# Two attention layers on eight cores: no zeroed rows, split loads, and projections moved into the first pass

### Which function is being tuned?

```python
# layer 0, x: (2, 64, 96, 96) as (b, c, n), n = 9216, 32 inner channels
theta, phi, g = proj(Wt, bt), proj(Wp, bp), proj(Wg, bg)
att = softmax(einsum('bcn,bcm->bnm', theta, phi), axis=-1)
x = einsum('bnm,bcm->bcn', att, g) projected by Wo, + bo + x
# layer 1, 8 query/key channels, 64 value channels
attn = softmax(einsum('bnd,bdm->bnm', q, k), axis=-2)
out = einsum('bcm,bnm->bcn', v, attn) + x
```

### What was edited?

The first layer's matmuls contract over the 96 (second pass: 98) rows in use, the second layer's scores over 32, and the zeroings go; the two rows of ones are written within the first pass. The weights are ordered anew and arrive in two transfers: 386 columns first on SyncE's queue, the rest on ScalarE's, and the parts of x alternate between the two queues. Six projections stay ahead of the first pass; the sums and differences of blocks 2 to 8 are made within it, in the way of the late blocks of `th` and `ph`, with four buffers `raw` in place of two. The first 40 units take eight tiles by one column part, then the same tiles by the next part, and so on; from the ninth tile on a tile's five units follow each other as before. Nine warming matmuls become twelve.

```diff
@@ -24,16 +24,19 @@
 P3 = 3 * D
 
 
-W_T, W_P, W_QK = 0, 2 * P3, 4 * P3
+W_BT, W_BP = 0, 1
+W_T = 2
+W_P = W_T + 2 * P3
+W_FIRST = W_P + 2 * P3
+W_QK = W_FIRST
 W_G = W_QK + 4 * D
 W_V = W_G + 2 * D
 W_O = W_V + 2 * C
 W_BG = W_O + 4 * C
 W_BV = W_BG + D
-W_BT = W_BV + C
-W_BP, W_BQK, W_BO = W_BT + 1, W_BT + 2, W_BT + 3
-W_LOW, W_BLOW = W_BT + 4, W_BT + 5
-W_COLS = W_BT + 6
+W_BQK = W_BV + C
+W_BO, W_LOW, W_BLOW = W_BQK + 1, W_BQK + 2, W_BQK + 3
+W_COLS = W_BQK + 4
 
 
 def attention_kernel(nc, x, wpack, out):
@@ -54,6 +57,7 @@
     A_AT = [2 * sum(AW[:u]) for u in range(AU)]
     A_UNITS = T * AU
     A_LEAD = 3
+    RAW = 4
     assert 2 * sum(AW) == H and max(AW) <= BANK
 
 
@@ -143,7 +147,7 @@
             nmT = sb("nmT", [TT, THIRDS, 2, 128], F32R, l0)
             with ExitStack() as pass_a:
                 absd = sb("absd", [128, AU, 2, BANK], F32, pass_a)
-                raw = sb("raw", [P3, 2, BANK], F32, pass_a)
+                raw = sb("raw", [P3, RAW, BANK], F32, pass_a)
             with ExitStack() as pass_b:
                 p0 = sb("p0", [128, P_SLOTS, UW], F32, pass_b)
                 psum_p = sb("psum_p", [128, 2, 2, 4, QW], F32, pass_b)
@@ -162,9 +166,10 @@
         ps = ctx.enter_context(nc.psum_tensor("ps", [128, 8, BANK], F32))
 
         warm_zero = sem("warm_zero")
-        w_in, x_in = sem("w_in"), [sem(f"x_in{k}") for k in range(PARTS)]
+        w_in, w_rest_in = sem("w_in"), sem("w_rest_in")
+        x_in = [sem(f"x_in{k}") for k in range(PARTS)]
         id_zero, ident_done, ones_done, w_half_done = sem("id_zero"), sem("ident_done"), sem("ones_done"), sem("w_half_done")
-        rest_zero, ones_rows = sem("rest_zero"), sem("ones_rows")
+        ones_rows = sem("ones_rows")
         proj_mm, proj_hi, proj_lo = sem("proj_mm"), sem("proj_hi"), sem("proj_lo")
         d_mm, d_read, s_mm, s_max = sem("d_mm"), sem("d_read"), sem("s_mm"), sem("s_max")
         late_hi, late_lo, g_done = sem("late_hi"), sem("late_lo"), sem("g_done")
@@ -173,7 +178,7 @@
         st_mm, p_exp, p_summed, p_used = sem("st_mm"), sem("p_exp"), sem("p_summed"), sem("p_used")
         y_copied, z_mm, z_copied, z_inv, y_done = (sem(n) for n in ("y_copied", "z_mm", "z_copied", "z_inv", "y_done"))
         wo_mm, x1_done = sem("wo_mm"), sem("x1_done")
-        q_zero, qk_mm, qk_hi_done, qk_done, k_in = (sem(n) for n in ("q_zero", "qk_mm", "qk_hi_done", "qk_done", "k_in"))
+        qk_mm, qk_hi_done, qk_done, k_in = (sem(n) for n in ("qk_mm", "qk_hi_done", "qk_done", "k_in"))
         q_in = [sem(f"q_in{k}") for k in range(X_SETS)]
         v_mm, v_out, v_done, last_vw_done = (sem(n) for n in ("v_mm", "v_out", "v_done", "last_vw_done"))
         t_mm, t_max, t_exp = sem("t_mm"), sem("t_max"), sem("t_exp")
@@ -182,12 +187,13 @@
         result_out = sem("result_out")
 
 
-        jobs = [(name, c) for c in range(CH) for name in ("sum", "diff")]
-        jobs[4:4] = [("theta", 0), ("theta", 1)]
+        FIRST_CHUNKS = 2
+        FIRST_TILES = FIRST_CHUNKS * BANK // 128
+        jobs = [("sum", 0), ("diff", 0), ("theta", 0), ("sum", 1), ("diff", 1), ("theta", 1)]
 
         def job_bank(k):
 
-            return (k - len(jobs)) % 8
+            return k + 2
 
 
 
@@ -196,10 +202,15 @@
         GT = 3
         BLOCK_UNITS = BANK // 128 * AU
         AT_UNIT = {}
+
+        for c in range(FIRST_CHUNKS, CH):
+            at = FIRST_TILES * (c // 2 - 1) + 3 * (c % 2)
+            AT_UNIT[at] = ("psum", c)
+            AT_UNIT[at + 1] = ("pdiff", c)
         for k in range(2, BLOCKS):
-            AT_UNIT[BLOCK_UNITS * (k - 2) + 13] = ("theta", k)
+            AT_UNIT[BLOCK_UNITS * (k - 2) + (13 if k > 2 else 29)] = ("theta", k)
         for k in range(BLOCKS):
-            AT_UNIT[BLOCK_UNITS * k + 3] = ("phi", k)
+            AT_UNIT[BLOCK_UNITS * k + 3 if k > 1 else 34 + 3 * k] = ("phi", k)
         for k in range(THIRDS - 1):
             AT_UNIT[AU * TT * (k + 1) + 18] = ("maxima", k)
         free = [BLOCK_UNITS * k + 18 for k in range(BLOCKS) if BLOCK_UNITS * k + 18 not in AT_UNIT]
@@ -217,7 +228,15 @@
             issued += len(ahead)
             A_ORDER += [("sum", g)] + ([AT_UNIT[g]] if since == 0 else []) + [("diff", k) for k in ahead]
         RING = [item for item in A_ORDER if item[0] != "sum"]
-        LATE = [item for item in RING if item[0] in ("theta", "phi")]
+        LATE = [item for item in RING if item[0] in ("theta", "phi", "psum", "pdiff")]
+
+        def a_unit(g):
+            return (g % FIRST_TILES, g // FIRST_TILES) if g < FIRST_TILES * AU else divmod(g, AU)
+
+
+        def psd_items(u):
+            last = -(-(A_AT[u] + 2 * AW[u]) // BANK) - 1
+            return LATE.index(("pdiff", last)) + 1 if last >= FIRST_CHUNKS else 0
 
         stacks = {"theta": (th, W_T, 1, W_BT), "phi": (ph, W_P, 2, W_BP)}
 
@@ -232,9 +251,9 @@
             return x_sb[:, k % CH * BANK:(k % CH + 1) * BANK]
 
         def split_target(name, c):
-            if name in ("sum", "diff"):
-                at = int(name == "diff") * H + c * BANK
-                return psd[0:P3, at:at + BANK], 2, W_BP if name == "sum" else None
+            if name in ("sum", "diff", "psum", "pdiff"):
+                at = int(name in ("diff", "pdiff")) * H + c * BANK
+                return psd[0:P3, at:at + BANK], 2, W_BP if name in ("sum", "psum") else None
             dst, _, lo, bias = stacks[name]
             return dst[0:P3, c * BANK:(c + 1) * BANK], lo, bias
 
@@ -263,8 +282,8 @@
 
         @block.sync
         def _(sp):
-            sp.dma_start(w[:, :], wpack).then_inc(w_in, 16)
-            for k in range(PARTS):
+            sp.dma_start(w[:, 0:W_FIRST], wpack[:, 0:W_FIRST]).then_inc(w_in, 16)
+            for k in range(0, PARTS, 2):
                 sp.dma_start(x_sb[:, k * PW:(k + 1) * PW], x[:, k * PW:(k + 1) * PW]).then_inc(x_in[k], 16)
 
 
@@ -285,7 +304,6 @@
                 return sp.dma_start(dst[0:D, h * H + at:h * H + end].bitcast(F32),
                                     qk[D * group:D * group + D, at:end].bitcast(F32))
 
-            sp.wait_ge(q_zero, 1)
             for k in range(X_SETS):
                 sp.wait_ge(qk_done, 4 * (k + 1))
                 move(psd, 0, k * X_SET, (k + 1) * X_SET).then_inc(q_in[k], 16)
@@ -307,29 +325,25 @@
         def _(pe):
 
             pe.wait_ge(warm_zero, 1)
-            for _ in range(9):
+            for _ in range(12):
                 nc.tensor.matmul(ps[:, 7, 0:128], warm[:, :], warm[:, :], start=True, stop=True)
 
 
             pe.wait_ge(w_in, 16)
             pe.wait_ge(w_half_done, 4)
             for k, (name, c) in enumerate(jobs):
-                if k >= 8:
-                    pe.wait_ge(proj_lo, k - 7)
                 if name == "sum":
                     pe.wait_ge(x_in[c], 16)
                 lhs = w_half[:, int(name == "diff"), :] if name in ("sum", "diff") else stack_weights(name, c)
                 nc.tensor.matmul(ps[0:P3, job_bank(k), :], lhs, block_of_x(c), start=True, stop=True).then_inc(proj_mm, 1)
 
 
-            pe.wait_ge(rest_zero, 2)
-
             def half_unit(k, g, banks):
-                t, u = divmod(g, AU)
+                t, u = a_unit(g)
                 for c in range(2):
                     col = A_AT[u] + c * AW[u]
-                    mm = nc.tensor.matmul(banks[:, c, 0:AW[u]], th[:, t * 128:(t + 1) * 128],
-                                          psd[:, k * H + col:k * H + col + AW[u]], start=True, stop=True)
+                    mm = nc.tensor.matmul(banks[:, c, 0:AW[u]], th[0:P3, t * 128:(t + 1) * 128],
+                                          psd[0:P3, k * H + col:k * H + col + AW[u]], start=True, stop=True)
                 return mm
 
             for n, (name, k) in enumerate(A_ORDER):
@@ -345,9 +359,12 @@
                 if name == "diff":
                     if k % BLOCK_UNITS == 0 and k >= 2 * BLOCK_UNITS:
                         pe.wait_ge(late_lo, LATE.index(("theta", k // BLOCK_UNITS)) + 1)
-                    if k < 2:
-
-                        pe.wait_ge(proj_lo, len(jobs) - (0 if k else 4))
+                    if k == 0:
+                        pe.wait_ge(proj_lo, len(jobs) - 1)
+                    elif k == 1:
+                        pe.wait_ge(proj_lo, len(jobs))
+                    elif k < FIRST_TILES * AU and k % FIRST_TILES == 0:
+                        pe.wait_ge(late_lo, psd_items(k // FIRST_TILES))
                     mm = half_unit(1, k, banks)
                 elif name == "maxima":
                     pe.wait_ge(ident_done, 1)
@@ -355,13 +372,16 @@
                     nc.tensor.transpose(banks[0:TT, 0, 0:128], nmh[:, k * TT:(k + 1) * TT].bitcast(F32), ident[:, :])
                     mm = nc.tensor.transpose(banks[0:TT, 0, 128:256], nml[:, k * TT:(k + 1) * TT], ident[:, :])
                 elif name == "g":
+                    pe.wait_ge(w_rest_in, 16)
                     for t in range(GT):
                         mm = nc.tensor.matmul(banks[:, 0, t * 2 * D:(t + 1) * 2 * D],
```

(58 more changed lines are left out.)

### What did one profiled run look like?

The page is one execution under the profiler, slowest core; times in us unless marked ns, Lnnn a source line. Parts: engine busy times, 40 slices in busy tenths (PEclk is TensorE's granted clock), DMA queues, the critical chain, the costliest instruction groups (busy, mean ns, idle before and its releaser), DMA issues.

```text
span 2024.1 us, 27509 instructions; the slowest of 8 cores (2014.2 to 2024.1 us)
## 1 busy us (share of the span) xinstructions
PE 1836.7 (91%) x10236; PEld 868.1 (43%) x10236; DVE 1904.6 (94%) x2181; ACT 1764.0 (87%) x2261; POOL 228.8 (11%) x369
## 2 busy tenths in 40 slices
PE   5999999989999999999999998888888888888887
PEld 2666666654444444444444444333333333333333
DVE  7999999999999899998999988999999999999998
ACT  3988888878888888888888878999999999999998
POOL 6111111120000000000000002111111111111111
PEclk7999999989999999999999999999999999999999
DMA  2000000000000000000000002000000000000000
GB/s 57 1 1 1 1 1 1 1 1 1 1 1 1 1 1 1 1 1 1 1 1 1 1 1 47 1 0 1 0 1 1 0 1 1 1 1 1 0 1 12
DMA packets 2655, 7.69 MB, mean 4 GB/s; under 512 B 424, under 2 KB 696, under 8 KB 2456
## 3 DMA queue, kind: packets, MB, share of 16 engines
q1 hardware_dynamic: 2520, 5.93, 1.2%
HBM read 2.90 MB, written 0.59 MB: 2 GB/s over the span
## 4 chain that ended last, share of the span: by engine, by line
DVE 29%; PE 14%; ACT 5%; issue 4%; DVEq 0%; ACTq 0%
DVE stat L755 27%; PE ps L382 6%; PE ps L391 6%; ACT ps L665 4%; ACT p_third L665 1%; PE ps L482 1%; DVE stat L787 1%; DVE stat L793 1%; DVE stat L829 1%; PE ps L396 0%; PE ps L467 0%; PE ps L423 0%; PE ps L527 0%; DVE z_sb L724 0%; PE ps L456 0%
## 5 line engine op out<-in xcount | busy, mean ns | idle before, releaser
L755 DVE TENSOR_REDUCE stat<-ps 128x1 f32<-128x1024 f32 x648 | 747.2, 1215 | 11.3 <-PE ps L482 11.2
L612 ACT ACTIVATE p<-ps 128x1536 f32<-128x1536 f32 x432 | 627.7, 1454 | 127.4 <-PE ps L382 127.4
L743 DVE TENSOR_TENSOR psum_p<-p,psum_p 128x1536 f32<-128x1536 f32 (+1 forms) x426 | 672.7, 1622 | 60.3 <-ACT p L612 47.5
L482 PE MATMUL ps<-psd,th 128*128 128x512 f32 x1296 | 471.4, 448 | 140.1 <-ACT ps L665 63.1
L665 ACT ACTIVATE ps<-ps,stat 128x1024 f32<-128x1024 f32 x432 | 470.2, 1088 | 17.5 <-DVE stat L755 17.5
L382 PE MATMUL ps<-th,ph 128*128 128x512 f32 x1296 | 416.6, 430 | 1.4 <-DVE part L712 1.4
L712 DVE CUSTOM_DVE_ANT_1 absd<-ps,absd 128x920 f32<-128x920 f32 (+1 forms) x360 | 381.7, 1115 | 12.1 <-PE ps L331 10.9
L331 PE MATMUL ps<-psd,th 128*128 128x460 f32 (+1 forms) x1440 | 377.1, 400 | 1.5 <-DVE part L712 0.7
L391 PE MATMUL ps<-p,gT 128*32 128x384 f32 x3456 | 368.4, 499 | 3.4 <-ACT z_sb L597 3.4
L482 PEld LDWEIGHTS ps<-psd,th 128*128 128x128 f32 x1296 | 195.4, 189 | 397.3 <-ACT ps L665 229.7
L570 ACT ACTIVATE absd<-ps 128x920 f32<-128x920 f32 (+1 forms) x360 | 322.7, 940 | 26.5 <-PE ps L331 12.6
(11 more groups left out here) (86 smaller groups left out, 651.8 us busy)
## 6 DMA issues: line engine op xcount, KB each, us to landing
x_sb<-x SPq DMA_DIRECT2D x9, 256.0 KB, 8.6
psd<-qk SPq DMA_DIRECT2D x6, 192.0 KB, 2.9
th<-qk SPq DMA_DIRECT2D x1, 576.0 KB, 6.7
w<-wpack SPq DMA_DIRECT2D x1, 531.0 KB, 6.1
out<-x_sb SPq DMA_DIRECT2D x2, 256.0 KB, 2.0
th<-qk SPq DMA_DIRECT2D x1, 384.0 KB, 4.6
th<-qk SPq DMA_DIRECT2D x1, 192.0 KB, 3.4
th<-nmT SPq DMA_DIRECT2D x6, 12.0 KB
```

Of the source, the lines that this page charges most:

```text
L482: mm = nc.tensor.matmul(buffer(r)[:, c, :], th[:, t * 128:(t + 1) * 128], psd[:, at:at + BANK], start=True, stop=True)
L612: nc.scalar.activation(p0[:, g % P_SLOTS, :], unit(g).rearrange("p a n -> p (a n)"), ACT.Exp)\
L743: nc.vector.tensor_tensor(total, mine, total, ALU.add).then_inc(p_summed, 1)
L755: nc.vector.tensor_reduce(stat[:, t % 2, NM + j:NM + j + 1], buffer(r).rearrange("p a n -> p (a n)"), AX.X, ALU.max, negate=True).then_inc ...
```

### How long did it take before?

| | us |
|---|---|
| time, median of 3 runs (lowest) | 2033.7 (2025.9) |
| the profiled execution: span of its slowest core | 2024.1 |
| VectorE busy over the span | 1904.6 |
| ScalarE busy over the span | 1764.0 |
| TensorE (PE) busy over the span | 1836.7 |
| GpSimd busy over the span | 228.8 |
| 8 projection passes from 24.27 us, granted clock 0.57 in that stretch, together | 5.75 |
| 28 projection passes from 31.58 us, granted clock 1.00, together | 12.18 |
| PE busy in the second layer, 1260 to 2024 us (764 us) | 618.1 |

### What did the forecast say?

The prediction took the kernel to be bound, where the change acts, by a nearly idle start, a first pass that VectorE fills, and the seam between passes. Gains of 28 and 7 us less 10 gave 25 us, to 2009 us, range 1994 to 2028.

### What happened to the run time?

The edit cost 9.1% of the run time.

The changed kernel takes 2210.3 us (median) against 2028.6 us before, measured side by side: the ratio is 1.091, 95% interval 1.087 to 1.094. It is slower by 9%, far outside the range of 1994 to 2028 us. Some executions of either kernel show a lower clock on one half of the chip and take some per cent longer; they count in a median, and every ratio leaves them out.

What follows compares the result with a forecast made beforehand.

Steps and rivals of the forecast that it cites:

- fewer rows should not change a matmul's time: Second pass and second layer: matmul counts and columns stay, so fewer contracted rows were forecast to change no time there.
- The rival: Second layer: 32 of 128 rows lower the clock, up to 2265 us; slower by over 2% was given 0.06.
- The start: Before the first maximum: without zeroing, scalings under 1 us, first maximum at some 17 us; gain about 28 us.
- The first pass: First layer's first pass: fourteen projections through ScalarE and GpSimd, stalls of some 3 us before three parts; cost about 10 us.
- The seam of the passes: Between first and second pass: rounding of the maxima no longer beside GpSimd's zeroing; gain about 7 us.
- The sum: Whole kernel: 28 - 10 + 7 = 25 us gained, to 2009 us, 1.2% less.

### Why was the prediction wrong?

**The main cause.** The kernel became 9% slower because the second layer's score matmuls contract over 32 rows in place of 128, and with that TensorE's granted clock stays at its lower level, 1.2 GHz, for as long as these matmuls run (0.50 from 1300 to 2000 us, where the kernel before had 1.00). The layer went from 798 to 994 us, +196 us of the +184 us between the two profiled spans. It was shown from both sides: the kernel before with this one line changed took 2215.1 us, and the changed kernel with this one line put back to 128 rows (and the zeroed rows that it needs) took 2021.8 us. With the rows varied within the changed kernel the clock in the layer was 0.50 at 32 rows, 0.50 at 64, between 0.5 and 0.87 and unsteady at 96, and 1.00 at 128. With 96, 64 and 32 rows one after the other within one execution it was above 0.50 only under the 96, whether they came first or last. What the runs do not settle is whether few rows bring a high clock down or only keep a low one from rising. At the start of the layer the clock fell from 1.00 on all 24 cores that began with 32 rows, and for a short time on 8 of the 16 that began with 128; beyond that, 32 and 64 rows only ran where it was low already. The rows that were added multiply zeros, so it is the rows that an instruction addresses that tell, not useful work.

**The step that failed: "fewer rows should not change a matmul's time".** With it the prediction put the second layer at no change, where 196 us came on. The counts and columns of the matmuls indeed stayed, and the 128-row matmuls beside them, which were not touched, slowed just as much (408 to 657 ns against 448 to 666 ns). What changed was the clock of the engine. The Trainium skill, in "TensorE: Matmul & The Clock Gate", section "Why this matters for your kernels", says "K=32 single mm = same time as K=128"; that agrees with the trace for a pair of them at a clock of 1.00 (0.73 us over 32 rows at the start of the layer, 0.73 us over 128 in the kernel before), but it does not carry over to a stage of them.

**The rival was named and given too small a chance.** The prediction had it as the strongest way to the other side, "with 32 of 128 rows the clock falls to its lower level in the second layer", and gave 0.06 to slower by over 2%. The mechanism was exactly this. Its time, up to 2265 us, was a bound: it scaled all of PE's busy time, which overlaps between matmuls, by 1.65, to 1020 us for a window of 764 us, while the whole layer went from 798 to 994. The 1.65 was rough too: the slow passes it was read from, 24.27 to 30.02 us, ran at a mean clock of 0.63 (the table's 0.57 is the mean from 20 to 30 us). Nothing in the trace before could tell the chance: there all long stages kept 1.00, but there every stack was contracted over 128 rows. That was the thing to notice: the trace held no stage of short contractions at all, so it gave no ground for confidence that they keep the clock. PE's busy share could not have told it either. The same page of the Trainium skill, section "What's actually happening", says that the gate follows "how busy the PE has been recently"; here the trace does not agree if busy is read from the profile's busy time, for PE was busy for 700 of 700 us at 0.50, and 569 of 700 us at 1.00; the measurement decides.

**The start was right, in part by luck.** The forecast was a gain of about 28 us, with the first maximum at some 17 us. It started at 17.55 us in place of 45.37, a gain of 27.8 us. The four scalings of the weights fell from 17.26 to 0.68 us with GpSimd's zeroing gone from beside them; the zeroing at the start was not put back by itself. The first projection, put at about 6.5 us, began at 8.28, after 2.63 us of waiting for x. From there to the first maximum it took 9.3 us in place of the 10 forecast, and the sum of 16.5 us had been rounded up to 17, which hid most of the rest.

**The first pass: the term was half of what it should have been.** The forecast was a cost of 10 us; the stretch from the first to the last maximum grew by 21.0 us, 20.8 of them in its first 40 units (44.8 us before, 65.6 after). The step that fell short was the pace: a column part of eight tiles was put at 8.7 us plus a wait of 3 us for GpSimd. The parts took 14.4, 14.2, 15.6, 10.4 and 11.0 us. Waits were forecast ahead of three of the parts. In the first part, the wait at the change was there as forecast (two steps of 2.78 and 2.30 us in place of 1.05 each, +3.0 us). What was left out is that each of the four projections holds up the next maximum, which starts 1.7 to 1.9 us after the one ahead of it, another 0.75 us each and 3.0 us together: the projection takes its turn in the two PSUM buffers that the difference scores use, and ScalarE copies it out before the next absolute value. And the clock slipped, to 0.82 from 46 to 62 us, the third part, where the trace before had 1.00 over its first 40 units. How the other parts split between clock, waits and projections was not tried.

**The seam of the passes: right in kind, 5 us rather than 7.** The rounding of the maxima fell from 7.52 to 0.18 us without the zeroing of `psd` beside it; when the zeroing was put back, it was 7.53 us again. The forecast was 7 us; the stretch from the last maximum to the second layer became 4.8 us shorter. Part was given back at the start of the second pass, where VectorE's first additions wait 4.5 us for ScalarE in place of 2.3, and ScalarE waits for scores, at a clock of 0.73 from 430 to 440 us. The kernel before has a low clock there too (0.50 from 443 to 451 us), so what makes the wait longer stays open.

**The sum.** Without the clock, the three terms make -27.8 + 21.0 - 4.8 = -11.6 us where 25 us were forecast. With the score matmuls at 128 rows, and the seam's zeroing back with them, 0.3% was left (ratio 0.997, interval 0.995 to 0.999): about 6 us, near what the start and the first pass make together (-27.8 + 21.0 = -6.8 us).

### What carries over to other kernels?

Cutting the contraction to the rows in use took nothing off a matmul here (0.73 us a pair over 32 rows as over 128, at a clock of 1.00), and it can halve the engine's clock for a whole stage: leave zeroed rows in a matmul, or try the short form by itself and read the granted clock before relying on it. When a change touches the shape of every matmul in a stage, ask whether the trace holds a stage of that shape; if it does not, the clock is an open term, here of 196 us, and not a footnote. Zeroing by GpSimd is best put where VectorE has no small copies or scalings from SBUF to SBUF: here four scalings took 17.26 us beside it and 0.68 us without it, and a copy 7.5 and 0.18 us.

### What did the runs show that was not expected?

A TensorE that is busy without a gap by the profile can sit at 1.2 GHz for some 970 us (busy for 967.8 of the 968 us from 1232 to 2200 us, clock 0.50), on all eight cores alike. The step between is not sharp: in the second layer 96 rows gave an unsteady clock and spans of 2135 to 2166 us on the eight cores of one execution, while the first pass of the same kernels, also over 96 rows, ran at 1.00 for over 300 us (1.00 from 60 to 400 us), with other columns, other data and more matmuls in the same time. Which of these makes the difference was not tried, nor whether it is the weight load or the matmul whose rows count.
